# Masks and bias of the narrow attentions added by VectorE between PSUM and SBUF, with a new order of all engines

## The edit

VectorE reads the scores from PSUM, adds the mask or bias, kept as f32 in SBUF, and writes four chunks of scores to SBUF; maximum, subtraction and exponential then work there in place. A PSUM bank is free when the addition has left it. The bias matmuls, their high and low parts and the rounding are gone; the bias lines are stored to HBM 128 times over, so that the window read needs no flip. The copy of v goes from VectorE to ScalarE, v has three buffers for two, and the quarters of all engines are reordered.

```diff
-        self.v = sb("v", [TOK, 2, 2, HEADS // 2, 2, 32], span=(first, last))
+        self.v = sb("v", [TOK, 3, 2, HEADS // 2, 2, 32], span=(first, last))
-        self.shifted = sb("shifted", [TOK, 2, 8, TOK])
-        self.probs = sb("probs", [TOK, 2, 8, TOK])
+        self.scores = sb("scores", [TOK, 4, 8, TOK])
...
-        sync.dma_start(lines, self.line[:, :]).then_inc(self.line_stored, 16)
+        sync.dma_start(lines, self.line[:, :].unsqueeze(1).to_broadcast([HEADS, TOK, 2 * TOK])).then_inc(self.line_stored, 16)
...
-    def bias_scores(self, pe, p, chunk):
-        wait_for(pe, self.s.shifted_ready, c if p in self.lean_pairs or (chunk == 0 and p - 1 in self.lean_pairs) else c - 1)
-            if self.relative is not None:
-                pe.matmul(bank, self.flip_r[:, :], self.bias_hi[:, heads, :], start=True, stop=False)
-                pe.matmul(bank, self.flip_r[:, :], self.bias_lo[:, heads, :], start=False, stop=False)
-            else:
-                pe.matmul(bank, self.core.ident_bf[:, :], self.mask_bf[:, :].unsqueeze(1).to_broadcast([TOK, QUADS, self.KP]),
-                          start=True, stop=False)
+    def multiply_scores(self, pe, p, chunks):
+        wait_for(pe, self.s.biased_ready, c)
...
+    def add_bias_to_scores(self, dve, p, chunk):
+        c = (self.base + p) * 4 + chunk
+        wait_for(dve, self.s.score_psum, c + 1)
+        wait_for(dve, self.s.probsT_psum, c - 3)
...
+        dve.tensor_tensor(self.buf.scores[:, chunk, :, 0:self.KL], self.banks_of(p, chunk)[:, :, 0:self.KL], bias,
+                          ALU.add).then_inc(self.s.biased_ready, 1)
     def find_max(self, dve, p, chunk):
-        wait_for(dve, self.s.score_psum, c + 1)
-        dve.tensor_reduce(self.buf.row_max[:, chunk % 2, :], self.banks_of(p, chunk)[:, :, 0:self.KP], AX.X,
+        wait_for(dve, self.s.biased_ready, c + 1)
+        dve.tensor_reduce(self.buf.row_max[:, chunk, :], self.buf.scores[:, chunk, :, 0:self.KL], AX.X,
                           ALU.max).then_inc(self.s.max_ready, 1)
+    def subtract_max(self, eng, p, chunk):
+        scores = self.buf.scores[:, chunk, :, 0:self.KL]
+        eng.tensor_tensor(scores, scores, self.buf.row_max[:, chunk, :].unsqueeze(2).to_broadcast([TOK, 8, self.KL]),
+                           ALU.subtract).then_inc(self.s.shifted_ready, 1)
     def exp_scores(self, act, p, chunk):
+        probs = self.buf.scores[:, chunk, :, 0:self.KL]
+        act.activation(probs, probs, ACT.Exp).then_inc(self.s.probs_ready, 1)
...
-    def copy_v(self, dve, p):
+    def copy_v(self, act, p):
...
     def vector(self, dve, t, r):
+        if middle and middle_pair in middle.lean_pairs:
+            middle.add_bias_to_scores(dve, middle_pair, r)
+            yield True
+        elif middle and r % 2 == 0:
+            middle.add_bias_to_scores(dve, middle_pair, r)
+            yield True
+            middle.add_bias_to_scores(dve, middle_pair, r + 1)
+            yield True
+        if r == 0 and back:
+            back.divide_by_sums(dve, back_pair, 0)
+            yield True
         if middle:
             middle.find_max(dve, middle_pair, r)
             yield True
             middle.subtract_max(dve, middle_pair, r)
             yield True
```

More of the change, by code:

```diff
@@ L194, in __init__ @@
         self.xnT = sb("xnT", [C, 2, 2 * TOK], span=front)
-        self.row_max = sb("row_max", [TOK, 2, 8])
-        self.shifted = sb("shifted", [TOK, 2, 8, TOK])
-        self.probs = sb("probs", [TOK, 2, 8, TOK])
+        self.row_max = sb("row_max", [TOK, 4, 8])
+        self.scores = sb("scores", [TOK, 4, 8, TOK])
         self.probsT = sb("probsT", [TOK, 2, 8 * TOK])
@@ L245, in __init__ @@
             late = (4 * phase - 2, 4 * phase + PAIRS + 1)
-            self.bias_hi, self.bias_lo = sb("bias_hi", [TOK, HEADS, TOK], F32R, late), sb("bias_lo", [TOK, HEADS, TOK], F32R, late)
-            self.natural = sb("natural", [TOK, HEADS, TOK], span=(4 * phase - 2, 4 * phase))
-            self.flip, self.flip_r = sb("flip", [128, 128], span=setup), sb("flip_r", [128, 128], F32R)
+            self.bias = sb("bias", [TOK, HEADS, TOK], span=late)
             self.table, self.onehot = sb("table", [32, HEADS], span=setup), sb("onehot", [32, 256], span=setup)
             self.line = sb("line", [HEADS, 256], span=setup)
-            self.line_psum, self.line_ready, self.line_stored, self.spread, self.rounded, self.bias_ready = (
-                core.sem(f"{name}_{what}") for what in (
-                    "line_psum", "line_ready", "line_stored", "spread", "rounded", "bias_ready"))
-        else:
-            self.mask_bf = sb("mask_bf", [TOK, self.KP], BF16)
-            self.mask_raw = sb("mask_raw", [TOK, self.KL], F32 if mask is None else U8, setup)
+            self.line_psum, self.line_ready, self.line_stored, self.spread = (
+                core.sem(f"{name}_{what}") for what in ("line_psum", "line_ready", "line_stored", "spread"))
+        else:
+            self.bias = sb("mask", [TOK, self.KL])
+            if mask is not None:
+                self.mask_raw = sb("mask_raw", [TOK, self.KL], U8, setup)
         if not self.own:
@@ L274, in setup_sync @@
         if self.relative is not None:
-            sync.dma_start(self.flip[:, :], self.relative["flip"]).then_inc(self.loaded, 16)
             sync.dma_start(self.table[:, :], self.relative["table"]).then_inc(self.loaded, 16)
             sync.dma_start(self.onehot[:, :], self.relative["onehot"]).then_inc(self.loaded, 16)
-            self.loads = 6
+            self.loads = 5
         else:
-            sync.dma_start(self.mask_raw[:, :], self.mask if self.causal is None else self.causal).then_inc(
-                self.loaded, 16)
+            to, source = (self.bias, self.causal) if self.mask is None else (self.mask_raw, self.mask)
+            sync.dma_start(to[:, :], source).then_inc(self.loaded, 16)
             self.loads = 2 if self.base == 0 else 4
@@ L288, in spread_sync @@
         sync.wait_ge(self.line_ready, 1)
-        sync.dma_start(lines, self.line[:, :]).then_inc(self.line_stored, 16)
+        sync.dma_start(lines, self.line[:, :].unsqueeze(1).to_broadcast([HEADS, TOK, 2 * TOK])).then_inc(self.line_stored, 16)
         sync.wait_ge(self.line_stored, 16)
-        window = bass.AP(tensor=lines.tensor, offset=0, ap=[[1, TOK], [2 * TOK, HEADS], [1, TOK]])
-        sync.dma_start(self.natural[:, :, :], window).then_inc(self.spread, 16)
+        window = bass.AP(tensor=lines.tensor, offset=0, ap=[[2 * TOK - 1, TOK], [2 * TOK * TOK, HEADS], [1, TOK]])
+        sync.dma_start(self.bias[:, :, :], window).then_inc(self.spread, 16)
     def set_ones(self, eng):
@@ L309, in scale_weights @@
             last = dve.tensor_scalar(self.cols[:, 0:1], self.cols[:, 0:1], self.scale_q, None, ALU.mult)
+        if self.scale_out != 1.0:
+            last = dve.tensor_scalar(self.w[:, 3, :], self.w[:, 3, :], self.scale_out, None, ALU.mult)
         last.then_inc(self.scaled, 1)
@@ L313, in setup_vector @@
         dve.wait_ge(self.loaded, 16 * self.loads)
-        if self.scale_out != 1.0:
-            dve.tensor_scalar(self.w[:, 3, :], self.w[:, 3, :], self.scale_out, None, ALU.mult)
         if self.mask is not None:
[L317 to L321, removed]
-        else:
-            last = dve.tensor_copy(self.flip_r[:, :], self.flip[:, :])
-        last.then_inc(self.prepared, 1)
+            dve.tensor_scalar(self.bias[:, :], self.mask_raw[:, :], 0, MASKED, ALU.not_equal, ALU.mult).then_inc(self.prepared, 1)
     def setup_tensor(self, pe):
         pe.wait_ge(self.scaled, 1)
-        if self.scale_out != 1.0 or self.relative is not None:
-            pe.wait_ge(self.prepared, 2 if self.mask is not None else 1)
+        pe.wait_ge(self.loaded, 16 * self.loads)
         wait_all(pe, self.guards.get("setup", ()))
@@ L339, in finish_setup_vector @@
         dve.wait_ge(self.projected, 1)
+        dve.wait_ge(self.loaded, 16 * self.loads)
         if self.relative is not None:
@@ L412, in banks_of @@
         return self.banks_score[chunk % 2 if p not in self.lean_pairs else 0]
-    def bias_scores(self, pe, p, chunk):
[L415 to L419, removed]
-            if self.relative is not None:
-                pe.wait_ge(self.bias_ready, 4)
-        wait_for(pe, self.s.shifted_ready, c if p in self.lean_pairs or (chunk == 0 and p - 1 in self.lean_pairs) else c - 1)
[L424 to L427, removed]
-                pe.matmul(bank, self.flip_r[:, :], self.bias_hi[:, heads, :], start=True, stop=False)
-                pe.matmul(bank, self.flip_r[:, :], self.bias_lo[:, heads, :], start=False, stop=False)
-            else:
-                pe.matmul(bank, self.core.ident_bf[:, :], self.mask_bf[:, :].unsqueeze(1).to_broadcast([TOK, QUADS, self.KP]),
-                          start=True, stop=False)
-    def scores(self, pe, p, chunks):
+    def multiply_scores(self, pe, p, chunks):
+        c = (self.base + p) * 4 + chunks[0]
```

(98 more changed lines are left out.)

73 lines of the change are left out of this document (21 added, 52 removed).

## What the kernel has to compute

```python
# layer 0 self-attention ("self0"): causal
att = jnp.einsum('bhqd,bhkd->bhqk', q, k) * (1.0 / np.sqrt(D))      # D = 8
att = jax.nn.softmax(jnp.where(causal, att, -jnp.inf), axis=-1)
# layer 1 self-attention ("self1"): a learned bias for each head and distance
bias = rel_bias_table[relative_position_bucket(mem - ctx)]          # (16, 128, 128)
att = jax.nn.softmax(scores * scale + bias, axis=-1)
# layer 1 cross-attention ("cross1"): 77 context tokens under one mask for all items
att = jax.nn.softmax(jnp.where(mask, MASK_FILL, scores), axis=-1)
```

## The kernel as it stood

| what | value |
|---|---|
| time, median (lowest) | 471.13 us (470.2 us) |
| profiled execution: time, span of its slowest core (5) | 468.3 us, 466.5 us |
| busy: PE, DVE, ACT, POOL | 400.1 us (86%), 315.7 us (68%), 226.1 us (48%), 118.0 us (25%) |
| chain that ended last | PE 67%, DVE 15%, ACT 10%, issue 6% |
| DVE L561 maximum, L568 subtraction, 128 x 1024 (means in the last stages) | 1219 ns, 1225 ns |
| DVE L592 copy of v, 128 x 256 | 417 ns |
| one pair of cross1, from the mask matmuls at 369.65 us to those at 383.56 us in the chain | 13.91 us |

### One profiled run, no edit

The page is one execution under the profiler, slowest core; times in us unless marked ns, Lnnn a source line. Parts: engine busy times, 40 slices in busy tenths (PEclk is TensorE's granted clock), DMA queues, the critical chain, the costliest instruction groups (busy, mean ns, idle before and its releaser), DMA issues.

```text
span 466.5 us, 9088 instructions; the slowest of 8 cores (458.8 to 466.5 us)
## 1 busy us (share of the span) xinstructions
PE 400.1 (86%) x3457; PEld 317.5 (68%) x3457; DVE 315.7 (68%) x763; ACT 226.1 (48%) x369; POOL 118.0 (25%) x194
## 2 busy tenths in 40 slices
PE   2688868889999998889999999688788888899785
PEld 1345546568898987779999999455566556566464
DVE  2567845759786876855676876546766766667886
ACT  3367733253543555451223342535656576777432
POOL 3200531012312464210345243210101100223432
PEclk9989977999999999989999999789999999999999
DMA  5600000000260000120240000000000000000001
GB/s 92 196 1 1 2 1 0 1 7 1 77 203 2 1 2 1 26 43 1 74 97 1 2 0 2 0 1 8 1 9 8 1 10 1 0 2 1 2 12 35
DMA packets 11319, 10.83 MB, mean 23 GB/s; under 512 B 4235, under 2 KB 9675, under 8 KB 10892
## 3 DMA queue, kind: packets, MB, share of 16 engines
q1 hardware_dynamic: 11276, 10.25, 8.4%
HBM read 9.70 MB, written 0.54 MB: 22 GB/s over the span
## 4 chain that ended last, share of the span: by engine, by line
PE 67%; DVE 15%; ACT 10%; issue 6%; DMA 1%; SPq 0%; POOLq 0%; DVEq 0%; POOL 0%; ACTq 0%
PE banks L454 7%; PE banks L1293 6%; PE banks L443 6%; PE banks L470 4%; PE banks L1278 3%; PE banks L1280 3%; PE banks L1279 3%; PE banks L431 3%; PE banks L1007 3%; PE banks L971 3%; PE banks L996 2%; PE banks L982 2%; PE banks L428 2%; DVE narrow_b_row_max L561 2%; ACT narrow_b_k_wide L533 2%
## 5 line engine op out<-in xcount | busy, mean ns | idle before, releaser
L561 DVE TENSOR_REDUCE narrow_b_row_max<-banks 128x8 f32<-128x1024 f32 (+1 forms) x32 | 32.3, 1011 | 36.8 <-PE banks L443 36.8
L129 POOL TENSOR_TENSOR var_eps<-moments,eps_col 128x2 f32<-128x2 f32 x24 | 4.7, 196 | 186.0 <-DVE moments L124 186.0
L515 ACT COPY narrow_b_probsT<-banks 128x1024 f32<-128x1024 f32 (+1 forms) x32 | 32.3, 1010 | 30.0 <-PE banks L454 29.9
L1338 ACT ACTIVATE moe_gate<-banks 128x512 f32<-128x512 f32 x32 | 19.1, 597 | 56.6 <-PE banks L1280 56.6
L454 PE MATMUL banks<-ident,narrow_b_probs 128*128 128x128 f32 (+1 forms) x256 | 35.5, 283 | 3.7 <-ACT narrow_b_probs L508 3.5
L1404 DVE TENSOR_TENSOR moe_hidden<-moe_gate,banks 128x512 f32<-128x512 f32 x32 | 21.9, 686 | 23.6 <-ACT moe_gate L1338 23.4
L454 PEld LDWEIGHTS banks<-ident,narrow_b_probs 128*128 128x128 f32 (+1 forms) x256 | 29.3, 147 | 8.9 <-ACT narrow_b_probs L508 6.0
L1293 PE MATMUL banks<-moe_wd,moe_hidden 128*128 128x128 f32 x256 | 34.4, 277 | 0.8 <-DVE moe_hidden L1404 0.5
L568 DVE TENSOR_TENSOR narrow_b_shifted<-banks,narrow_b_row_max 128x1024 f32<-128x1024 f32 (+1 forms) x32 | 32.4, 1012 | 3.0
L897 POOL TENSOR_TENSOR cross_probs<-cross_exps,cross_inv_sums 128x616 f32<-128x616 f32 x16 | 19.5, 1216 | 58.9 <-DVE cross_inv_sums L1164 58.9
L561 DVE TENSOR_REDUCE narrow_a_row_max<-banks 128x8 f32<-128x1024 f32 x16 | 19.5, 1220 | 19.7 <-PE banks L443 19.7
(11 more groups left out here) (287 smaller groups left out, 1111.9 us busy)
## 6 DMA issues: line engine op xcount, KB each, us to landing
moe_gate_raw<-in_moe_gate SPq DMA_DIRECT2D x1, 1024.0 KB, 6.7
moe_up_raw<-in_moe_up SPq DMA_DIRECT2D x1, 1024.0 KB, 10.3
moe_wd<-in_moe_down SPq DMA_DIRECT2D x1, 1024.0 KB, 12.9
self_natural<-bias_lines SPq DMA_DIRECT2D x1, 1024.0 KB, 7.6
x_all<-in_x SPq DMA_DIRECT2D x4, 128.0 KB, 6.2
self_w<-in_self_w SPq DMA_DIRECT2D x2, 256.0 KB, 3.4
cross_w_raw<-in_cross_wq SPq DMA_DIRECT2D x1, 512.0 KB, 8.5
cross_w_raw<-in_cross_wv SPq DMA_DIRECT2D x1, 512.0 KB, 11.6
```

Source lines behind the costliest of these rows:

```text
L515: act.copy(self.buf.probsT[0:self.KL, chunk % 2, :], self.banks_probsT[0:self.KL, :]).then_inc(self.s.probsT_ready, 1)
L561: dve.tensor_reduce(self.buf.row_max[:, chunk % 2, :], self.banks_of(p, chunk)[:, :, 0:self.KP], AX.X, ALU.max).then_inc(self.s.max_ready, 1)
```

## Timing with the edit

Change in run time: -0.6%.

The kernel takes 468.17 us (median of 18 runs) against 471.07 us before: a ratio of 0.994, 95% interval 0.9927 to 0.9957. That is 0.6% faster. The ratio leaves out the runs, 2 of the 18 after among them, in which the cores of one die show a lower granted clock and a span some per cent longer. The two profiled executions are nearer than the medians, 468.56 us (span 466.7 us, core 7) and 468.3 us (466.5 us, core 5), so a comparison of stages in the two traces is good to some 3 us, an estimate from the 2.9 us between the medians and the 0.2 us between the spans.

The account below looks back on a forecast made before the run. TensorE's order was taken as the bound, VectorE close behind and bounding the self-attentions after the change. self0 5 us slower, self1 3, cross1 4, edges and rounding 2 us faster: 4 us off, 467 us predicted, range 453 to 481.

Parts of the forecast that it names:

- The prices of the passes: VectorE in the attentions: four additions of about 1.2 us, priced like the subtraction, 4.9 us a pair; no shorter pass from SBUF.
- self0 was put at 5 us slower: First self-attention: pairs go from 16.57 us to 17.8 us, 4 x 1.2 = 5 us slower, VectorE becoming the bound.
- VectorE's load of a pair before, 12.9 us: self0: VectorE's busy share 15.56/20 of a 16.57 us pair, 12.9 us; with 4.5 us more, 17.4 us.
- self1 was put at 3 us faster: Self-attention after the experts: pairs go from 18.64 us to 17.8 us, 4 x 0.8 = 3 us faster, VectorE nearly full.
- cross1 was put at 4 us faster: Cross-attention after self1: pairs go from 13.91 us to 12.9 us, 4 x 1.0 = 4 us faster; TensorE still counts.
- The edges were put at 2 us faster: Edges and the dropped rounding, taken together: 2 us faster.
- The strongest way to a slower kernel: Self-attentions: VectorE filled only to 90%, pairs 19.3 us, self0 losing 11 us, self1 3 us; slower by over 2%: 0.14.

## Afterwards

### Why the prediction was nearly right in the time, and wrong in its terms

The prediction was 467 us, nearly a draw: TensorE is relieved, VectorE gets a third pass over the scores and becomes the bound of the self-attentions, and the two cancel. Measured were 468.17 us, 0.6% faster. This mechanism is the main cause, and runs show both sides of it, but relief and pass alone do not cancel: what else the change has makes up the rest. With the mask and bias matmuls alone taken from the kernel before, it took 440.4 us: the relief is worth 31 us (26 to 34, by the interval of the ratio). With the third pass then added to VectorE in the old order, it took 481.6 us: the pass costs 41 us. The change takes 468.2 us, so what else it has, the new order of the engines, the buffers and the copy of v on ScalarE, gives 13 us back; which of the three does was not shown. From the other side, the change without the maximum pass of the two self-attentions took 445.8 us. VectorE is busy 88% to 98% of the self-attentions, where it was about 62% to 78% in the kernel before.

The prices of the passes held. The addition took 1214 ns from PSUM, the maximum 1208 ns and the subtraction 1225 ns from SBUF; 1.2 us had been taken from the subtraction out of PSUM, with no shorter pass expected from SBUF. The Trainium skill, page "VectorE: DVE Perf Modes", section "The perf-mode tier table", lists a two-input f32 operation and a reduction at 1×, the base rate, in SBUF as in PSUM; the trace agrees, with 1214 ns from PSUM and 1208 and 1225 ns from SBUF.

The terms of the sum were off, and happened to cancel, so the closeness of 467 to 468.17 us is in part luck:

- self0 was put at 5 us slower. Its last output came 1.6 us later. The mis-sized step is VectorE's load of a pair before, 12.9 us. It was read from a single stretch, 30 to 50 us, that held more than one pair's share. The stretches on either side of 40 us, in the kernel before, give less (us, then busy us of PE, PEld, DVE, ACT and POOL, then clock, DMA share and GB/s):

```profile
20.00:40.00 20.00, 14.39 (x119) 8.69 (x118) 14.25 (x21) 13.57 (x21) 1.59 (x3) 0.91 0.01 2
40.00:60.00 20.00, 16.80 (x176) 11.03 (x180) 14.33 (x23) 15.70 (x23) 8.57 (x6) 1.00 0.01 2
```

  These are 28.58 us in 40, or 11.8 us in a pair's 16.57 us. With 4.5 us more that is 16.3 us, just under the old period, and not 17.4 us above it. The kernel after bears this out: from the last subtraction of its first pair to that of its second, 31.8 to 48.3 us, VectorE is busy 16.1 us of 16.5.

- self1 was put at 3 us faster. From the experts' last product to self1's last output it took 94.1 us before and 86.9 us after, 7.2 us less. All but 0.3 us of that lies in the first pair, whose output came 41.7 us after the experts in the kernel before and 34.8 us in the kernel after; from the first output to the last 52.4 us became 52.1 us. The prediction priced the steady pairs alone, and the 0.8 us that it gave each of them did not come: it put a pair at 17.8 us, and the pairs took 18.6 us. VectorE's load was smaller than the 17.4 us predicted, 16.7 us a pair, but VectorE was not nearly full with it: between the first output and the third it was busy 33.3 of 37.25 us, 89%. The gain of the first pair comes from TensorE's relief: without the bias matmuls, in the old order, its output came 33.6 us after the experts, and 39.4 us with the third pass added. The gain of 7.2 us belongs to the slowest cores; on the other seven of either kernel self1 took 91.7 to 91.9 us before and 86.6 to 86.8 us after, 5 us less.

- cross1 was put at 4 us faster, 1.0 us a pair. From self1's last output to the second pair's output 27.4 us became 25.3 us, so the early pairs did gain about 1 us each. The end then lost 4.6 us: from the third pair's output to the end 40.8 us became 45.4 us, with TensorE's granted clock at 0.73 and 0.80 there, where it was 1.00. With TensorE given spare matmuls ahead of the scores, in the same order, the clock was 1.00 and that end took 41.5 us. So 3.9 of the 4.6 us are the lower clock's, and the new order of that stage costs 0.7 us at most. The prediction had not priced it. The other seven cores of the kernel after, at 0.89 and 1.00, lost 2.3 us there.

- The edges were put at 2 us faster. From self0's last output to the experts' last product it took 168.9 us instead of 166.1 us, 2.8 us more, and with self0's loss that product came 4.3 us later than before. The new order gives ScalarE's copies for the first pair of self1 a quarter later, TensorE waits 2.9 us for the k copy, and for a few microseconds afterwards the experts' matmuls follow one another every 0.21 us instead of 0.12 us. With these copies alone put a quarter earlier the kernel took 465.5 us, 2.7 us less, and the experts ended 3.5 us earlier.

The strongest way to a slower kernel, a VectorE filled only to 90% with pairs of 19.3 us and a kernel of 485 us, came about by half: VectorE was filled to 89% in self1, but with its smaller load the pairs took 18.6 us. (The 485 us also leave out the 6 us that the sum takes off for cross1 and the edges; with them it is 479 us.) With the third pass in the old order the price did come about: 481.6 us with self1's pairs at 19.7 us between the first three outputs, VectorE busy 88% of that time.

The lower clock costs time inside the self-attentions too, and the prediction did not price that either. The cores of one execution run the same program, at different clocks. In the changed kernel without the maximum pass of the self-attentions, three cores took 25.2 us from self0's second output to its third, at a clock of 1.00, four took 29.8 to 30.1 us, at 0.83, and the last 28.2 us, at 0.88. One core at 1.00 and one at 0.83, in the same columns:

```profile
60.05:85.27 25.22, 20.98 (x180) 14.40 (x184) 19.04 (x34) 11.21 (x18) 1.62 (x3) 1.00 0.01 2
```

```profile
61.38:91.21 29.83, 25.78 (x180) 18.28 (x184) 19.23 (x34) 11.21 (x18) 1.62 (x3) 0.83 0.01 2
```

The same 180 matmuls keep TensorE busy 21.0 or 25.8 us, and VectorE's work is the same. In the kernel after that stretch took 27.1 us on a core with 1.00 and 29.5 us on the slowest core, with 0.83. In self1 no core of the kernel after was above 0.87 from the first output to the third, so what the clock costs there stays open. Spare matmuls in TensorE raised it a little but also kept VectorE waiting for its scores, 8.8 us in 65 us, and that kernel took 480.3 us.

### What to carry to other kernels

When work moves from the bounding engine to one with slack, compute the receiver's load over whole periods of the pipeline, not over one stretch, and compare it with the old period: here 16.3 us against 16.6 us in self0, and nothing was left to lose or gain before any wait was counted. A receiver with room for its load is still not full: in self1 it was busy 89% of the time. Price the first and last items of a stage apart from the steady ones, and look at what the old order placed between two stages, since a reorder made for the steady state cost 2.7 us at one edge. A relieved engine can also pay afterwards, through its clock, in the next stage where it bounds again: here 3.9 us at the end of the program, on the slowest core. And the cores of one execution, where they differ in clock, are an experiment that costs nothing.

### What the runs showed of the hardware

- The end of the program depends on TensorE's clock. The same pair of column matmuls takes 0.88 us in the kernel before and 1.71 us in the kernel after, in the stretch where the granted clock is 0.73. Before, then after:

```profile
432.36 0.88 PE banks L1683 x2
```

```profile
428.70 1.71 PE banks L1669 x2
```

  These are TensorE's two levels, 2.4 and 1.2 GHz, and the duration nearly doubles from the one to the other. From 421 us on TensorE waited three times in the kernel after, for 0.7, 1.0 and 0.7 us. In the kernel before it waited three times as well, for 0.8, 0.7 and 0.7 us, at a clock of 1.00, so these waits by themselves do not tell why the clock fell. The Trainium skill, page "TensorE: Matmul & The Clock Gate", section "What's actually happening", describes the low rate as the default that activity lifts; no run here shows what lifted it.

- Score matmuls on four groups of 32 rows ran side by side, eight instructions in 1.14 us, and lost that when each was preceded by a matmul over 128 rows: two in 1.12 us. The kernel with them took 594.1 us, and 480.3 us with the same matmuls ahead of the scores. The Trainium skill, page "TensorEngine Tiling (Array Packing)", section "Key Properties", says that a change of the tiling mode drains TensorE. The trace fits that, but shows only that the matmuls no longer run side by side: two instructions alone take what eight took together, and a drain cannot be told apart from it.
